# Counting stage of a graph kernel: edges re-read in step order, one-hots on VectorE in a straight program

## The edit

In the setup the edge numbers are no longer loaded in edge order. SP stores `src` beside `dst` as rows in DRAM, with a row of padding at the end. From the bounds of the windows VectorE computes for each of the 420 steps which unit it visits and which window it belongs to; POOL gathers the edges of each step's unit by 24 indirect loads (4 x 3 x 2, behind the scatters of the group table). VectorE makes keys that are already relative to the step's window and limits them to -1 and 500, so that an edge of another window matches no column; TensorE transposes them in 24 pieces, and they lie in step order in `key_r` and `lo_r`.

In the counting stage VectorE makes all three `hot_lo` and all three `hot_key` of a step, in a program written out for all 420 steps with fixed addresses, with one scalar per partition each. ScalarE only evicts windows (and copies the bank in f32 for the windows that may have counts over 256). TensorE keeps its loops over groups and windows, now with step numbers as bounds. The test for large counts is one pass per such window after the stage; the memset of `ut` comes after it.

```diff
-ET = UNITS * EU
+RT = E // (EU * P) + NW
+RC = -(-RT // P)
...
             sp.dma_start(dst_rows[SROWS - 1:SROWS, last:SR], pads_i[0:1, 0:SR - last]).then_inc(pad_out, 16)
+            sp.dma_start(dst_rows[SROWS:SROWS + 1, :], pads_i[0:1, :]).then_inc(pad_out, 16)
+            sp.dma_start(src_rows[0:SROWS - 1, :], src[0:(SROWS - 1) * SR].rearrange("(r c) -> r c", c=SR)).then_inc(src_out, 16)
...
+            pool.wait_ge(units_ready, 1)
+            pool.wait_ge(src_out, 64)
+            for c in range(RC):
+                for q in range(EU):
+                    for k, ids in enumerate((src_rows, dst_rows)):
+                        pool.indirect_dma_start(er[:, k, c, q * P:(q + 1) * P], None, ids.rearrange("r (h e) -> (r h) e", e=P),
+                                                bass.IndirectOffsetOnAxis(ap=unit_i[:, c, q:q + 1], axis=0)).then_inc(er_in, 16)
...
-                units = window_units(mybir.EngineType.PE, v)
+                iters = window_iters(mybir.EngineType.PE, v)
...
-                    with pe.Fori(units[b], units[b + 1] + 1) as i:
+                    with pe.Fori(iters[b], iters[b + 1]) as r:
                         for q in range(EU):
-                            if q == 1:
-                                pe.wait_ge(lo_ready, i + w + 2)
-                            pe.wait_ge(hot_ready, EU * (i + w) + q + 1)
+                            pe.wait_ge(hot_ready, EU * r + q + 1)
...
-            for k, a in enumerate((src, dst)):
-                act.dma_start(er[:, k, 0:6, :], a[0:6 * P * P].rearrange("(c r p) -> r c p", p=P, r=P)).then_inc(er_in, 16)
-                act.dma_start(er[0:full - 6 * P, k, 6, :], a[6 * P * P:full * P].rearrange("(r p) -> r p", p=P)).then_inc(er_in, 16)
...
-                        act.wait_ge(lo_ready, i + w + 1)
-                        act.nop(nofuse=True)
-                        for q in range(1, EU):
-                            act.activation(hot_sq[:, q - 1, :], iota_lo[:, :], ACT.Square,
-                                           bias=minus_lo[:, bass.ds(EU * i + q, 1)]).then_inc(sq_done, 1)
-                        act.wait_ge(sq_done, (EU - 1) * (i + w + 1))
-                        act.wait_ge(hot_used, EU * (i + w + 1))
-                        act.activation(hot_lo[:, 1:EU, :], hot_sq[:, :, :], ACT.Relu, bias=one_col[:, :], scale=-1.0).then_inc(lo_ready, 1)
...
+                    act.wait_ge(win_ps, w + 1)
+                    act.nop(nofuse=True)
+                    act.activation(cnt[:, :, bass.ds(w * WIN, WIN)],
+                                   bank[b % 4][:, 0:CW].rearrange("p (n h) -> p h n", h=NT), ACT.Copy).then_inc(win_ev, 1)
+                    with act.If(w < hw):
+                        act.wait_ge(left_out, w * 16 + 16)
...
+                        act.activation(full[:, :], bank[b % 4][:, 0:CW], ACT.Copy).then_inc(left_ready, 1)
...
+            dve.wait_ge(er_in, 16 * RC * EU * 2)
+            lows, keys = (er[:, k, :, :].bitcast(F32) for k in range(2))
+            link(dve.tensor_scalar(keys, er[:, 1, :, :], float(NT), None, ALU.mult))
+            link(dve.tensor_scalar(eh[:, :, :], er[:, 0, :, :], 7, None, ALU.arith_shift_right))
+            link(dve.tensor_tensor(keys, keys, eh[:, :, :], ALU.add))
+            link(dve.tensor_tensor(keys, keys, iter_win[:, :].unsqueeze(2).to_broadcast([P, RC, EU * P]), ALU.subtract))
+            link(dve.tensor_scalar(keys, keys, -1.0, float(CW), ALU.max, ALU.min))
+            link(dve.tensor_scalar(er[:, 0, :, :], er[:, 0, :, :], P - 1, None, ALU.bitwise_and))
+            dve.tensor_copy(lows, er[:, 0, :, :]).then_inc(er_ready, 1)
             dve.wait_ge(owner_in, 16)
...
-                    with dve.Fori(units[b], units[b + 1] + 1) as i:
-                        for q in range(EU):
-                            dve.wait_ge(hot_used, EU * (i + w) + q + 1)
...
-                            if q == 0:
-                                dve.tensor_scalar(hot_lo[:, 0, :], iota_lo[:, :], minus_lo[:, bass.ds(EU * i, 1)], 0.0,
-                                                  ALU.add, ALU.is_equal)
-                            dve.tensor_scalar(hot_key[:, q, :], iota_key[:, :], w500[:, bass.ds(w, 1)],
-                                              kb[:, bass.ds(EU * i + q, 1)], ALU.add, ALU.is_equal).then_inc(hot_ready, 1)
...
+            for r in range(RT):
+                for q in range(EU):
+                    ge(dve, hot_used, EU * (r - 1) + q + 1)
+                    dve.tensor_scalar(hot_lo[:, q, :], iota_lo[:, :], lo_s[:, q, r:r + 1], None, ALU.is_equal)
+                    dve.tensor_scalar(hot_key[:, q, :], iota_key[:, :], key_s[:, q, r:r + 1], None,
+                                      ALU.is_equal).then_inc(hot_ready, 1)
+            dve.wait_ge(win_ev, NW)
+            with dve.Fori(0, hw) as w:
+                dve.wait_ge(left_or, w + 1)
+                dve.nop(nofuse=True)
+                dve.scalar_tensor_tensor(out=left_any[:, :].rearrange("p (n h) -> p n h", h=NT),
...
-            dve.wait_ge(win_ev, NW)
+            link(dve.memset(ut[:, :, :], 1.0))
```

More of the change, by code:

```diff
@@ L230, in program @@
         left = sb("left", [P, CW], BF16, ginx)
+        full = sb("full", [P, CW], F32, ginx)
         left_any = sb("left_any", [P, CW], BF16, ginx)
@@ L401, in _ @@
                 sp.nop(nofuse=True)
-                sp.dma_start(left_d[bass.ds(w, 1)].rearrange("a p c -> p (a c)"), left[:, :]).then_inc(left_out, 16)
+                sp.dma_start(full_d[bass.ds(w, 1)].rearrange("a p c -> p (a c)"), full[:, :]).then_inc(left_out, 16)
             sp.wait_ge(flag_ready, 1)
@@ L413, in _ @@
                     with sp.Fori(0, hw) as w:
-                        sp.dma_start(left[:, :], left_d[bass.ds(w, 1)].rearrange("a p c -> p (a c)")).then_inc(left_in, 16)
+                        sp.dma_start(full[:, :], full_d[bass.ds(w, 1)].rearrange("a p c -> p (a c)")).then_inc(left_in, 16)
                         sp.wait_ge(left_kept, hw * c + w + 1)
@@ L450, in _ @@
             iota(w500[:, :], [[CW, NW]])
+            iota(win_no[:, :], [[1, NW + 1]])
             for m in (identf, identb):
@@ L1322, in windows @@
-            def windows(v, units, dense, first=False):
-                for b in range(WG):
-                    w = WG * v + b
-                    with dve.Fori(units[b], units[b + 1] + 1) as i:
-                        for q in range(EU):
-                            dve.wait_ge(hot_used, EU * (i + w) + q + 1)
-                            dve.nop(nofuse=True)
-                            if q == 0:
-                                dve.tensor_scalar(hot_lo[:, 0, :], iota_lo[:, :], minus_lo[:, bass.ds(EU * i, 1)], 0.0,
-                                                  ALU.add, ALU.is_equal)
-                            dve.tensor_scalar(hot_key[:, q, :], iota_key[:, :], w500[:, bass.ds(w, 1)],
-                                              kb[:, bass.ds(EU * i + q, 1)], ALU.add, ALU.is_equal).then_inc(hot_ready, 1)
-                    if b == 0 and not first or b > 0 and dense:
-                        keep_left(w - 1, (b + 3) % 4)
-                    if b == 0 and not dense:
-                        dve.sem_inc(left_past, WG - 1)
@@ L1341, in _ @@
-            windows(0, window_units(mybir.EngineType.DVE, 0), True, True)
-            with dve.Fori(1, NW // WG) as v:
-                units = window_units(mybir.EngineType.DVE, v)
-                with dve.If(WG * v >= hw):
-                    windows(v, units, False)
-                with dve.If(WG * v < hw):
-                    windows(v, units, True)
-            keep_left(NW - 1, 3)
+            for r in range(RT):
+                for q in range(EU):
+                    ge(dve, hot_used, EU * (r - 1) + q + 1)
+                    dve.tensor_scalar(hot_lo[:, q, :], iota_lo[:, :], lo_s[:, q, r:r + 1], None, ALU.is_equal)
+                    dve.tensor_scalar(hot_key[:, q, :], iota_key[:, :], key_s[:, q, r:r + 1], None,
+                                      ALU.is_equal).then_inc(hot_ready, 1)
```

163 lines of the change are left out of this document (83 added, 80 removed).

## The program it belongs to

```
def _gin_conv(x, src, dst, eps, wa, ba, wb, bb, n_nodes):
    agg = jax.ops.segment_sum(x[src], dst, num_segments=n_nodes)
    h = (1.0 + eps) * x + agg
    h = jax.nn.relu(h @ wa + ba) @ wb + bb
    return h
...
dst = jnp.minimum((3125 * jax.random.uniform(...) ** 2.0).astype(jnp.int32), 99999)
...
x = _layernorm(x + _L0_gnn_ref(...), axis=-1)
x = _layernorm(x + _L1_gnn_ref(...), axis=-1)
```

## Baseline

| | us |
|---|---|
| median of 3 runs | 3288.56 (3280.67 to 3291.44) |
| profiled execution | 3286.88, span 3285.1 |
| TensorE / VectorE / ScalarE / POOL busy | 2003.8 / 2389.4 / 1237.6 / 1212.4 |
| setup, to the start of the main loop | about 270 |
| counting stage | about 2339 to 3126 |

### Profiler output for the unedited kernel

How to read it: one execution, slowest core, us unless ns; L and a number is a source line. 1 busy time by engine, 2 the same in 40 slices (tenths; PEclk the granted TensorE clock), 3 DMA queues, 4 the chain that set the end, 5 groups by cost and what they waited for, 6 DMA issues and landing times.

```text
span 3285.1 us, 43876 instructions
## 1 busy us (share of the span) xinstructions
PE 2003.8 (61%) x6488; PEld 807.8 (25%) x6489; DVE 2389.4 (73%) x3816; ACT 1237.6 (38%) x2426; POOL 1212.4 (37%) x1306
## 2 busy tenths in 40 slices
PE   0003777777777777777777304665476666656688
PEld 0001333333333333333333102222122111112233
DVE  3635888888888888888888699899887666656610
ACT  2121323333333322323333003333377677767711
POOL 4034777777777777777777100000000000000000
PEclk9999999999999999899999658999688889988887
DMA  3331111111111111111112104664000000000000
GB/s 127 124 126 46 49 44 48 49 49 49 49 49 46 49 49 49 44 49 49 49 49 49 68 0 139 184 187 145 0 2 1 1 1 1 1 2 1 1 1 3
DMA packets 86542, 166.54 MB, mean 51 GB/s; under 512 B 29606, under 2 KB 46091, under 8 KB 85248
## 3 DMA queue, kind: packets, MB, share of 16 engines
q1 hardware_dynamic: 44066, 103.18, 9.3%
q0 software_dynamic: 37584, 34.07, 5.5%
q10 hardware_dynamic: 4762, 28.14, 2.1%
HBM read 100.19 MB, written 65.60 MB: 50 GB/s over the span
## 4 chain that ended last, share of the span: by engine, by line
POOL 30%; issue 27%; ACT 10%; PE 9%; DVE 9%; DMA 8%; DVEq 3%; ACTq 2%; POOLq 1%; SPq 1%
POOL hb L509 28%; ACT hot_sq L929 5%; ACT hot_lo L933 4%; DMA md<-group_sums 4%; PE quad L737 2%; PE quad L699 2%; DVE mt L1211 2%; PE bank L665 2%; DVEq L298 1%; POOL srow L462 1%; POOL estc L491 1%; ACTq L929 1%; DVE md L1230 1%; POOL idxi L505 1%; DMA edge_rows<-rows 1%
## 5 line engine op out<-in xcount | busy, mean ns | idle before, releaser
L509 POOL DMA_INDIRECT hb<-x_table,idxi x888 | 976.7, 1100 | 320.3 <-issue 236.7
L598 PE MATMUL bank<-em,identf 128*128 128x512 f32 x1776 | 939.7, 634 | 90.0 <-ACT spb L848 79.8
L1148 DVE TENSOR_TENSOR em<-quad,hb 128x1024 f32<-128x1024 f32 x444 | 524.1, 1218 | 284.5 <-DMA hb<-x_table,idxi 265.7
L699 PE MATMUL quad<-hot_key,hot_lo 128*128 128x500 bf16 x1260 | 441.2, 415 | 227.9 <-ACT hot_lo L933 129.9
L1334 DVE TENSOR_SCALAR hot_key<-iota_key,w,kb 128x500 bf16<-128x500 f16 x1260 | 468.4, 406 | 28.2 <-PE quad L699 17.5
L588 PE MATMUL quad<-wst,eft 100*128 100x512 bf16 x888 | 280.7, 421 | 301.0 <-DVE em L1148 300.8
L598 PEld LDWEIGHTS bank<-em,identf 128*128 128x128 f32 x1776 | 332.4, 202 | 354.4 <-issue 217.1
L929 ACT ACTIVATE hot_sq<-iota_lo,minus_lo 128x128 bf16<-128x128 f16 x840 | 289.6, 392 | 131.3 <-issue 80.9
L837 ACT ACTIVATE em<-em 128x1024 f32<-128x1024 f32 x222 | 234.7, 1057 | 233.3 <-DVE em L1185 224.7
L1156 DVE TENSOR_TENSOR em<-em 128x1024 f32<-128x1024 f32 x222 | 270.3, 1218 | 0.0
L1332 DVE TENSOR_SCALAR hot_lo<-iota_lo,minus_lo 128x128 bf16<-128x128 f16 x420 | 106.6, 254 | 222.9 <-issue 168.1
(11 more groups left out here) (252 smaller groups left out, 1867.8 us busy)
## 6 DMA issues: line engine op xcount, KB each, us to landing
md<-group_sums SPq DMA_DIRECT2D x136, 384.0 KB, 3.0
group_sums<-spb SPq DMA_DIRECT2D x111, 384.0 KB, 2.4
edge_rows<-rows ACTq DMA_DIRECT2D x8, 2490.2 KB
hb<-x_table,idxi POOLq DMA_INDIRECT x888, 2.4
ef_in<-in_edge_attr ACTq DMA_DIRECT2D x8, 781.2 KB
fence<-fence_d SPq DMA_DIRECT2D x1, 3840.2 KB, 11.5
blk<-edge_rows,estc POOLq DMA_INDIRECT x112, 3.1
srow<-dst_rows,found_i POOLq DMA_INDIRECT x25, 6.1
```

Of the source, the lines that this page charges most:

```text
L509: pool.indirect_dma_start(hb[:, b, j, :], None, x_table, bass.IndirectOffsetOnAxis(ap=idxi[:, b, j:j + 1], axis=0)).then_inc(h_in[b], 16)
L598: mm = pe.matmul(bank[5][:, :], identf[:, :], em[:, b, j, :, :, :].rearrange("p i a o -> p (i a o)"), start=(j == 0), stop=(j == G - 1))
L699: pe.matmul(bank[b % 4][:, 0:CW], hot_lo[:, q, :], hot_key[:, q, :], start=False, stop=False).then_inc(hot_used, 1)
L1148: dve.tensor_tensor(em[:, b, 2 * q:2 * q + 2, :, :, :].rearrange("p j i a o -> p (j i) (a o)"), quad[:, 2 * q % 4:2 * q % 4 + 2, :].rearra ...
```

## Expected

ScalarE's chain, 1.50 us per step, was taken as the bound, with group starts second. Stage 550 + 18 + 63 + 20 = 651 instead of 787; 3287 - 136 + 3 + 2 = 3156 us; range 3105 to 3225, the forecast's own 3120 to 3195.

## On the chip

Faster: a run takes 5.2% less time than it did.

The changed kernel takes 3118.26 us (median of 4, 3111.6 to 3120.49) against 3288.64 before: a ratio of 0.948, 95% interval 0.946 to 0.950. The profiled execution took 3118.3 us, with a span of 3116.5; the span before was 3285.1, so 168.6 us went. The three parts: the counting stage starts with its first hot_lo at 2346.55, 7.3 us later than before; from there to the convolutions it lasts 610.5 us instead of 787, 176.5 less; the convolutions take what they took (159.5 against 159).

The account below looks back on a forecast made before the run.

Parts of the forecast that it names:

- window ends: Counting stage, end of each window: two zero products delay the next product, leaving 0.11 us on VectorE 160 times, 18 us.
- group starts: Counting stage, nine starts of 16 windows: TensorE still loads 17 window bounds, 7.0 us each, 63 us.
- low clock: Counting stage at 1.2 GHz: a step costs about 1.73 us instead of 1.35 for 90 us of work; 20 us taken.
- setup and tail: Before and after the counting stage: +3 us for re-read edges, +2 us for the moved memset and large-count test.
- One step: Counting stage: VectorE makes three hot_lo and three hot_key, hot_key 0.350 us, a step 1.31 us, 550 us for 420.
- Who answers VectorE: Counting stage: a buffer is free 1.17 us after its hot_lo, wanted at 1.31, 0.14 to spare except at window ends.
- round trip: Counting stage: from one hot_lo through hot_key and product until its buffer is free, 0.17 + 0.40 + 0.60 = 1.17 us.
- Setup: Before the main loop: 24 edge loads, 34 us, and seven passes, 6 us, hide in own_p's wait; +3, range -4 to +17.
- VectorE faster than its round trip: Rival, counting stage: VectorE's instructions follow more closely, the 1.17 us circle with TensorE sets the step; total 3119, chance 0.13.
- free second scalar: Rival, hot_key in the counting stage: dropping the second scalar gains nothing, hot_key stays 0.406 us; total 3206, chance 0.12.
- late code: Rival, counting stage: VectorE's straight program waits for 22 code packets at 7.0 us each, 154 us; total 3310, chance 0.06.
- the low clock throughout: Rival, counting stage: TensorE's clock stays at 0.50, a window costs 4.54 us; total 3295, chance 0.04.

## Looking back

### Why the prediction was right, and where it was not

The forecast of 3156 was 38 us too slow; 3118 lies inside the range, but just below the forecast's own of 3120. The mechanism was the one named: ScalarE's chain goes, VectorE's own issue sets the step, TensorE's group starts remain. The terms were sized less well: three came out too high by 49 us together, and some 11 us that were overlooked or taken too low made up for a part of that. Term by term, us:

| term | predicted | measured |
|---|---|---|
| steps: 420 x 1.31 | 550 | 534 (1.27 a step) |
| window ends | 18 | 0 |
| group starts | 63 | 64, and 5.5 at the first |
| low clock | 20 | 5 |
| end of the stage | - | 2 |
| setup and tail | +5 | +8 |

*One step.* hot_key was forecast at 0.350 us and is 0.347; the runs show why, one scalar per partition less (0.402 with it, and no change by the operation). No row of before had this form, so that 0.350 came so near was in part luck in a choice between 0.330 and 0.406. The 16 us lie in the spacing alone, 0.16 + 0.26 instead of 0.17 + 0.27, 1260 times: starts read to 0.01 us carry that much.

*Who answers VectorE.* This step failed. It took 0.59 us from a product's start to VectorE's start out of the earlier trace rows, the loop's program, and carried it into a straight one. The loop had register work behind its wait, 0.15 to 0.17 us; without it the answer takes 0.42. So the round trip is 0.99 us and not 1.17, its slack against a step is 0.28 and not 0.14, and a window's end, 0.25 late, fits in, though only by 0.03 to 0.04 us (0.46 against 0.42 in the first piece of the timeline): 18 us became 0.

*Low clock.* In part the same error: after the group start the product started at 2485.14 and VectorE at 2485.81, 0.67 us; 0.17 + 0.40 + 0.67 = 1.24 still fits in 1.27. Only window ends stand out there, eight times. And there was less of it: the granted clock was 0.93 over the stage, so some 2 x 0.07 x 610 = 85 us passed at the lower level, and for about 40 of them TensorE stood idle at a group start. That leaves some 45 us of work where the forecast had 90; they cost 5 us, not 20.

*Group starts.* 7.0 each was right, nine times. That the first one counts too was overlooked: before, VectorE loaded its own bounds at the same time, now it waits 5.5 us. And nothing in the prediction asked what the 6.6 us are; most of it is range checks.

*Setup.* +3 was forecast and 8 came. The loads do hide in the wait for own_p: the edges land at 259.3, own_p at 261.8 (in the run with the setup's work moved). But the seven passes stand behind the loads in VectorE's program and take 8.4 us; 2.5 of them run while own_p is still on its way, the other 5.9 stand out, and a wait for the transposes and the longer copies are the rest. The upper end of the range counted the passes in full; the value taken let them hide.

*The rivals.* The time of 3118 is that of "VectorE faster than its round trip" (3119), but not its mechanism: in full run VectorE works on without a gap, and the product that frees a buffer is always there in time. The Trainium skill's price (VectorE: DVE Perf Modes, "The TRN2 errata"), an estimate of 0.28 us a pair, was too low against the 0.42 measured. The free second scalar is excluded by the 402 ns, late code by 26 packets without a wait, the low clock throughout by 0.93.

### What to carry to other kernels

A reaction time read from a loop holds register work that a straight program doesn't have: before carrying it over, look for a place where the waiting engine has nothing to compute. When a chain is taken away, price what then sets the pace by the spacing of its starts, not by durations, and ask of every fixed stall that remains what instructions stand in it; here 4.9 us of 6.7 were checks of values that the program itself had made, at each of ten starts. And work that is moved into a wait is only hidden as far as it ends before that wait would have.

### What the hardware showed that was not expected

- A second scalar per partition costs 0.06 us in a 500-column pass on VectorE (0.347 to 0.402, spacing 0.42 to 0.48); a second operation with a constant costs nothing.
- The range check of a loaded register (two rows) costs TensorE 0.29 us; the load itself takes 1.37 us for 17 registers and 0.59 for 5.
- Three products with addresses from registers cost TensorE 1.48 us a step; with fixed addresses it kept up with VectorE's 1.27.
- GpSimd's small passes (0.2 us elsewhere) took 0.6 to 1.0 us while VectorE made its passes over the edges (the run with the setup's work moved):

```profile
268.90 0.96 DVE L1152 TENSOR_SCALAR eh<-er 128x1536 int32<-128x1536 int32 x1
269.29 0.61 POOL L516 COPY estc<-est_i 128x1 int32<-128x1 int32 x1 [24.78 <-issue]
...
271.69 1.76 DVE L1154 TENSOR_TENSOR er<-er,iter_win 128x1536 f32<-128x1536 f32 x1
272.51 0.97 POOL L516 COPY estc<-est_i 128x1 int32<-128x1 int32 x1
...
286.93 0.20 POOL L516 COPY estc<-est_i 128x1 int32<-128x1 int32 x1
```

Two of GpSimd's passes start within a pass of VectorE and end 0.04 us after it does (269.90 after 269.86, 273.48 after 273.45); the last is alone. The Trainium skill (SBUF — State Buffer, "SBUF: two separate sides") has the two engines take turns at a port pair for whole instructions, where VectorE's instruction has two inputs in SBUF or runs in a mode that uses two ports. These rows agree with it. In the run with GpSimd's one-hots no such turn is seen on VectorE: its hot_key took a few nanoseconds more on the mean, where a pass of GpSimd takes 0.8 us.
